# Bounds votes spread over 125 partitions, the order subtraction on VectorE, the middle-stage step ahead of its item's sums, and the second layer's first edge data loaded by GpSimd

## The edit

The parts that the text speaks of, from the diff:

- The item bounds are read as 125 rows of 5 (and 3 more of the next row), so `vote_bounds` works on `[125, 5]` tiles. The 625 first destinations are still read into one partition as well (`raw_bases`). There are five bound loads in place of three.
- The subtraction that finds falls in the order moves from GpSimd to the end of `vote_bounds` on VectorE. `passes_ready` is raised in `judge`.
- ScalarE and TensorE take the first layer's block step ahead of the item's own rows.
- GpSimd issues the loads of the second layer's first edge attributes and features after its last gather of the first layer; the synchronising queue no longer does so between the last blocks.

```diff
-        raw_bounds = scratch[0:1, 1563:1563 + 2 * NIT].bitcast(i32).rearrange("p (k i) -> p k i", k=2)
+        raw_bases = scratch[0:1, 0:NIT].bitcast(i32)
+        ends = scratch[0:1, 640:642]
+        raw_bounds = scratch[0:NBODY, 704:704 + 13].bitcast(i32)
+        bounds_f = scratch[0:NBODY, 720:728]
+        spans = scratch[0:NBODY, 736:751]
...
             sp.sem_inc(layers[1].turned, 1)
-            load_edges(layers[1], 0, 0)
-            load_feats(layers[1], 0, 0, 3)
+            sp.sem_inc(layers[1].meta_in, 3 * 16)
+            sp.sem_inc(layers[1].ef_in, 2 * PAIRS * 16)
             store_up(done, LAST * P)
             store_x1(done, (LAST + 1) * P)
-            load_feats(layers[1], 0, 3, 4)
             store_up(done + 1, (LAST + 1) * P)
-            load_feats(layers[1], 0, 4, 6)
             after(sp, sp_turn, x1_stored, 16 * (done + 1))
...
-            bounds = dst.rearrange("(a i e) -> a i e", a=1, e=G * P)
-            pool.dma_start(raw_bounds[:, 0, :], bounds[:, :, 0], allow_slow_non_contiguous=True).then_inc(bounds_in, 16)
-            pool.dma_start(raw_bounds[:, 1, :], bounds[:, :, G * P - 1],
+            edges = dst.rearrange("(r i e) -> r i e", i=BODY, e=G * P)
+            bases = dst.rearrange("(a i e) -> a i e", a=1, e=G * P)
+            pool.dma_start(raw_bases, bases[:, :, 0], allow_slow_non_contiguous=True).then_inc(bounds_in, 16)
+            pool.wait_ge(bounds_zeroed, 1)
+            pool.dma_start(raw_bounds[:, 0:BODY], edges[:, :, 0], allow_slow_non_contiguous=True
+                           ).then_inc(bounds_in, 16)
+            pool.dma_start(raw_bounds[0:NBODY - 1, BODY:BODY + 3], edges[1:NBODY, 0:3, 0],
+                           allow_slow_non_contiguous=True).then_inc(bounds_in, 16)
+            pool.dma_start(raw_bounds[:, BODY + 3:2 * BODY + 3], edges[:, :, G * P - 1],
...
-            pool.wait_ge(order_in, 16)
-            nc.gpsimd.tensor_tensor(falls, d1[:, 0:C1 - 1], d1[:, 1:C1], ALU.subtract).then_inc(fallen, 1)
...
+                if L.n == 1:
+                    pool.dma_start(raw_ea[0:MT], tiles(ea4)[0:MT, :]).then_inc(first_ea, 16)
+                    for i in range(2 * PAIRS):
+                        pool.dma_start(*feats(i, 0)).then_inc(first_ef, 16)
...
+                    if L.n == 0:
+
+                        after(pool, pool_turn, x1_out, p * NBODY * NSTS[0] + (NBODY - CH) * NSTS[0])
...
+                            if L.n == 0 and j in STEPS[0]:
+                                seq = n * BODY + j
+                                after(act, act_turn, L.added, p * (NIT + 1) + seq + 2)
+                                at = act.value_load(block_i[0:1, ds(seq + 1, 1)], min_val=0, max_val=NODES - 2 * P)
+                                step((p * NBODY + n) * NSTS[0] + STEPS[0].index(j), at)
                             after(act, act_turn, L.land[j], 16 * G * (p * NBODY + n) + 16 * G)
                             copy_picks(L, j, n + 1)
...
-                dve.wait_ge(bounds_in, 48)
-                link(v.tensor_tensor(small[0:P - 1, 1:2], d1[0:P - 1, C1 - 1:C1], small_i[0:P - 1, 1:2], ALU.is_gt))
-                link(v.tensor_scalar(base_f[:, 1:NIT + 1], raw_bounds[:, 0, :], float(CAP), None, ALU.min))
-                spans = scratch[0:1, 0:3 * NIT - 2]
-                v.tensor_tensor(spans[:, 0:NIT], raw_bounds[:, 1, :], base_f[:, 1:NIT + 1], ALU.subtract)
-                v.scalar_tensor_tensor(out=spans[:, NIT:2 * NIT - 1], in0=base_f[:, 2:NIT + 1], scalar=-1.0,
-                                       in1=base_f[:, 1:NIT], op0=ALU.add, op1=ALU.subtract)
-                v.scalar_tensor_tensor(out=spans[:, 2 * NIT + 1:3 * NIT - 2], in0=base_f[:, 4:NIT + 1],
-                                       scalar=float(W - P), in1=base_f[:, 1:NIT - 2], op0=ALU.add, op1=ALU.subtract)
-                v.tensor_scalar(spans[:, 2 * NIT - 1:2 * NIT], base_f[:, 1:2], float(P - W), None, ALU.subtract)
-                link(v.tensor_scalar(spans[:, 2 * NIT:2 * NIT + 1], base_f[:, NIT:NIT + 1], -1.0,
+                dve.wait_ge(bounds_in, 80)
+                v.tensor_tensor(small[0:P - 1, 1:2], d1[0:P - 1, C1 - 1:C1], small_i[0:P - 1, 1:2], ALU.is_gt)
+                v.tensor_scalar(bounds_f, raw_bounds[:, 0:BODY + 3], float(CAP), None, ALU.min)
+                link(v.tensor_scalar(base_f[:, 1:NIT + 1], raw_bases, float(CAP), None, ALU.min))
+                v.tensor_tensor(spans[:, 0:BODY], raw_bounds[:, BODY + 3:2 * BODY + 3], bounds_f[:, 0:BODY],
+                                ALU.subtract)
+                v.scalar_tensor_tensor(out=spans[:, BODY:2 * BODY], in0=bounds_f[:, 1:BODY + 1], scalar=-1.0,
+                                       in1=bounds_f[:, 0:BODY], op0=ALU.add, op1=ALU.subtract)
+                v.scalar_tensor_tensor(out=spans[:, 2 * BODY:3 * BODY], in0=bounds_f[:, 3:BODY + 3],
+                                       scalar=float(W - P), in1=bounds_f[:, 0:BODY], op0=ALU.add, op1=ALU.subtract)
+                v.tensor_scalar(ends[:, 0:1], base_f[:, 1:2], float(P - W), None, ALU.subtract)
+                link(v.tensor_scalar(ends[:, 1:2], base_f[:, NIT:NIT + 1], -1.0,
                                      float((LAST + 1) * P + W - 1), ALU.mult, ALU.add))
-                link(v.tensor_reduce(small[0:1, 2:3], spans, axis=AX.X, op=ALU.max))
-                link(v.tensor_scalar(small[0:1, 2:3], small[0:1, 2:3], W - 0.5, None, ALU.is_gt))
+                v.tensor_reduce(small[0:NBODY, 2:3], spans, axis=AX.X, op=ALU.max)
+                link(v.tensor_reduce(small[0:1, 3:4], ends, axis=AX.X, op=ALU.max))
+                link(v.tensor_scalar(small[0:NBODY, 2:4], small[0:NBODY, 2:4], W - 0.5, None, ALU.is_gt))
+                v.tensor_tensor(falls, d1[:, 0:C1 - 1], d1[:, 1:C1], ALU.subtract).then_inc(fallen, 1)
...
+                v.tensor_copy(small_i[:, 0:1], flag[:, 2:3]).then_inc(passes_ready, 1)
...
+                        if L.n == 1 and r in (0, 2):
+                            pe.wait_ge((first_ea, None, first_ef)[r], (16, None, 2 * PAIRS * 16)[r])
                         turn(L, p, 0, r)
...
+                                if j in STEPS[0]:
+                                    t = (p * NBODY + n) * NSTS[0] + STEPS[0].index(j)
+                                    linear(t)
+                                    turn_rows(t)
+                                    table_rows(t)
                                 pe.wait_ge(L.hot_ready, p * (NIT + 1) + seq + 2)
```

More of the change, by code:

```diff
@@ L60, in build_gnn @@
     LAST = NB - 2
+    ROW_LAST_MACRO = (LAST + 1) * P - (IM + 1) * W - 2 * P
+    assert ROW_LAST_MACRO >= (4 + 2 * NE8) * P
     h0_table = nc.dram_tensor("h0_table", (NODES, P), f32, kind="Internal").ap()
@@ L159, in build_gnn @@
         bounds_in = sem("bounds_in")
+        bounds_zeroed = sem("bounds_zeroed")
         fallen = sem("fallen")
@@ L181, in build_gnn @@
         up_done = sem("up_done"); up_out = sem("up_out"); x1_stored = sem("x1_stored"); up_stored = sem("up_stored")
+        first_ea = sem("first_ea"); first_ef = sem("first_ef")
         fin_staged = sem("fin_staged"); fin_x = sem("fin_x"); fin_ready = sem("fin_ready")
@@ L249, in build_gnn, with feats @@
                               Wov[MUL * (1 - k):MUL * (2 - k), :]))
+        tiles = lambda ap: (ap.rearrange("(t e) -> t e", e=P) if len(ap.shape) == 1 else
+                            ap.rearrange("(t e) c -> t (e c)", e=P))
+        def feats(i, macro):
+            items = ea8.rearrange("(i t b e) c -> i t b (e c)", b=16, e=8, t=G)
+            q, k = i // 2, i % 2
+            return (raw_ef[q:q + PAIRS * (IM - 1) + 1:PAIRS, :, k, :],
+                    items[ds(IM * macro, IM), min(2 * q + k, G - 1), :, :])
         block = ctx.enter_context(nc.Block())
@@ L263, in _ @@
             sp.dma_start(arena[0:TAIL, (NB - 1) * P:NB * P], x[(NB - 1) * P:N, :]).then_inc(x_in[-1], 16)
-            tiles = lambda ap: (ap.rearrange("(t e) -> t e", e=P) if len(ap.shape) == 1 else
-                                ap.rearrange("(t e) c -> t (e c)", e=P))
             edge_data = [[(raw_ends[:, 0, :], src), (raw_ends[:, 1, :], dst), (raw_w[:, :], ew)],
@@ L270, in load_feats @@
             def load_feats(L, macro, a, z):
-                items = ea8.rearrange("(i t b e) c -> i t b (e c)", b=16, e=8, t=G)
                 for i in range(a, z):
-                    q, k = i // 2, i % 2
-                    sp.dma_start(raw_ef[q:q + PAIRS * (IM - 1) + 1:PAIRS, :, k, :],
-                                 items[ds(IM * macro, IM), min(2 * q + k, G - 1), :, :]).then_inc(L.ef_in, 16)
+                    sp.dma_start(*feats(i, macro)).then_inc(L.ef_in, 16)
             def load_edges(L, prep, macro):
@@ L579, in walk_body @@
                                         copy_turned(L, p, m + 1, r)
[L580 to L584, removed]
                     with act.Fori(0, M) as m:
@@ L619, in link @@
                 dve.wait_ge(chain, links[0])
```

(6 more changed lines are left out.)

## The computation

```python
h = relu(layernorm(x))
x = x + segment_sum(edge_weight[:, None] * h[src], dst) @ W.T + b     # first layer
h = relu(layernorm(x))
# second layer: node_feats = h, s and v are its scalar and vector parts
s = s @ W_up_s / sqrt(32); v = einsum('nui,uw->nwi', v, W_up_v) / sqrt(32)
w0..w3 = split(silu(silu(edge_attr_8 @ A1 + b1) @ A2 + b2) @ A3)      # per edge
m = [ss*y_s*w0, sum_i(vs*y_v)/sqrt(3)*w3, ss*y_v*w1, vs*y_s*w2]       # ss, vs gathered by src; y = edge_attr_4
message = segment_sum(m, dst) / 10
x = x + [ms @ W_out_s, einsum(mv, W_out_v)] / sqrt(64)
```

## Where the time went without the edit

| what | us |
|---|---|
| median of 3 runs | 7978.54 (7978.1 to 7983.6) |
| the profiled execution's own time | 7979.39 |
| its span | 7977.6 |
| GpSimd busy | 5968.8 (75%) |
| TensorE matmul busy | 5972.6 (75%) |
| VectorE busy | 4218.6 (53%) |
| ScalarE busy | 3393.6 (43%) |
| first gather of the first layer starts | 78.83 |
| last gather of the first layer starts | 4006.48 |
| the two stores of the last table rows are issued | 4022.73 and 4026.20 |
| first gather of the second layer starts | 4029.88 |

### One profiled run, no edit

How to read it: one execution, slowest core, us unless ns; L and a number is a source line. 1 busy time by engine, 2 the same in 40 slices (tenths; PEclk the granted TensorE clock), 3 DMA queues, 4 the chain that set the end, 5 groups by cost and what they waited for, 6 DMA issues and landing times.

```text
span 7977.6 us, 172075 instructions
## 1 busy us (share of the span) xinstructions
PE 5972.6 (75%) x30832; PEld 5088.4 (64%) x30832; DVE 4218.6 (53%) x14890; ACT 3393.6 (43%) x10847; POOL 5968.8 (75%) x6263
## 2 busy tenths in 40 slices
PE   3666666666666666666688899889988988898898
PEld 3555555555555555555567777777777777777777
DVE  5333333333333333333356666666666766666666
ACT  2111111111111111111157677767767776777677
POOL 5777777777777777777767777777777777777777
PEclk9999999999999999999999999999999999999999
DMA  4222222222222222222222222222222222222222
GB/s 114 65 66 66 65 67 66 65 66 67 65 66 66 66 66 65 66 67 65 67 64 68 68 66 66 71 66 66 66 71 65 67 69 68 66 66 71 66 66 69
DMA packets 487411, 540.76 MB, mean 68 GB/s; under 512 B 188913, under 2 KB 381061, under 8 KB 487108
## 3 DMA queue, kind: packets, MB, share of 16 engines
q0 software_dynamic: 200128, 410.07, 19.9%
q1 hardware_dynamic: 286964, 127.59, 5.8%
q10 hardware_dynamic: 144, 1.60, 0.1%
HBM read 466.51 MB, written 72.26 MB: 68 GB/s over the span
## 4 chain that ended last, share of the span: by engine, by line
POOL 41%; issue 27%; PE 21%; ACT 4%; DMA 2%; POOLq 2%; ACTq 1%; DVE 1%; DVEq 0%; SPq 0%
POOL rows L416 41%; PE bank L1074 7%; PE bank L991 4%; PE bank L974 3%; PE bank L980 3%; ACT arena L425 2%; DMA rows<-up_table,picks 2%; POOLq L229 1%; PE bank L955 1%; PE bank L967 1%; ACTq L425 1%; PE bank L1016 1%; ACT scratch L500 1%; ACT arena L491 1%; DVE scratch L859 0%
## 5 line engine op out<-in xcount | busy, mean ns | idle before, releaser
L416 POOL DMA_INDIRECT rows<-h_table,picks x3125 | 2976.5, 952 | 1010.0 <-issue 1009.7
L416 POOL DMA_INDIRECT rows<-up_table,picks x3125 | 2972.5, 951 | 984.2 <-issue 926.3
L1057 PE MATMUL bank<-hot,rows 128*128 128x64 f32 x6250 | 1464.9, 421 | 900.7 <-DMA rows<-h_table,picks 882.8
L1057 PEld LDWEIGHTS bank<-hot,rows 128*128 128x128 f32 x6250 | 1384.3, 329 | 998.7 <-issue 941.6
L425 ACT ACTIVATE arena<-rows,arena 128x128 f32<-128x128 f32 x6250 | 1784.1, 363 | 40.8 <-issue 12.5
L1074 PEld LDWEIGHTS bank<-hot,scratch 128*128 128x128 f32 x12500 | 1630.6, 198 | 241.5 <-DVE scratch L859 108.7
L1074 PE MATMUL bank<-hot,scratch 128*128 128x64 f32 x12500 | 1608.2, 277 | 46.5 <-DVE scratch L859 46.2
L845 DVE TENSOR_REDUCE arena<-arena 128x64 f32<-128x192 f32 x1250 | 534.6, 428 | 933.5 <-ACT arena L425 921.6
L991 PE MATMUL bank<-a_pair,scratch 128*128 128x256 f32 (+1 forms) x3756 | 995.1, 375 | 0.0
L788 DVE TENSOR_TENSOR scratch<-bank,arena 128x128 f32<-128x128 f32 x376 | 109.6, 291 | 1670.4 <-PE bank L1004 1670.4
L425 ACT ACTIVATE picks<-src_t 128x5 int32 (+1 forms) x1255 | 256.0, 204 | 1568.0 <-DMA rows<-h_table,picks 1175.4
(11 more groups left out here) (121 smaller groups left out, 5087.5 us busy)
## 6 DMA issues: line engine op xcount, KB each, us to landing
rows<-h_table,picks POOLq DMA_INDIRECT x3125
rows<-up_table,picks POOLq DMA_INDIRECT x3125
up_table<-scratch SPq DMA_DIRECT2D x377, 64.0 KB
x_table<-scratch SPq DMA_DIRECT2D x376, 64.0 KB
arena<-in_edge_attr_dram SPq DMA_DIRECT2D x162, 100.0 KB
scratch<-x_table SPq DMA_DIRECT2D x251, 64.0 KB
out_dram<-arena SPq DMA_DIRECT2D x251, 64.0 KB
arena<-in_edge_attr_dram SPq DMA_DIRECT2D x27, 250.0 KB
```

The source lines that it names most:

```text
L416: pool.indirect_dma_start(out=rows[:, s, :], out_offset=None, in_=L.table[:, :], in_offset=bass.IndirectOffsetOnAxis(ap=picks[:, s:s + 1], ...
L1057: last = mm(b_sums[j][:, 0:W], rows[:, G * j + t, :], hot[:, third, t, :], start=t == 0, stop=t == G - 1)
```

## Timing with the edit

New time over old: 0.9958, so close to no change.

The changed kernel takes 7948.19 us (median of 6 runs, 7943.6 to 7951.84) against 7981.65 us before (6 runs, 7978.1 to 7983.6). The ratio is 0.9958 with a 95% interval of 0.9947 to 0.9968: 0.42% faster, where 0.11% was forecast and 7962 us was the low end of the range.

The account below looks back on a forecast made before the run. GpSimd's stream of gathers was taken to bound both layers. From 7978.5 us, 3 us less in the prologue and 5.7 us less between the layers gave 7970 us, a gain of 0.11%, with a range of 7962 to 7978 us.

Parts of the forecast that it names:

- The change touches neither their number nor their pace: Both layers' gather streams: 3125 gathers each, some 3930 us per layer, unchanged in count and pace.
- The prologue, forecast 3 us shorter: Ahead of the first gather (78.8 us): cheaper votes less later-landing loads, stores perhaps not following fully; counted as 3 us.
- the 4 us that were worked out for it: Prologue compute: 7 us back from votes and subtraction, against bounds loads landing 3 us later.
- 5.4 were expected: VectorE in the prologue: about 2 us for votes in 125 rows, about 3.4 us for the subtraction.
- the doubt that the stores might not follow: Prologue: the table's stores queue behind the weight loads and may not follow ScalarE fully.
- The turn between the layers, forecast 5.7 us shorter: Gap of 22.45 us between the layers: falls by 5.7 us to about 17 us, from two terms.
- That term: Between the layers: with the last block step taken ahead, VectorE's last addition comes about 4.3 us earlier.
- The other term: Between the layers: table stores no longer queue behind feature loads, another 1.4 us.
- The steps inside the first layer win nothing: First layer's moved block steps: no gain, since the gathers hide them.
- The rival to the slow side: First layer: moved step lengthens each of 3125 gathers by 5 ns, 16 us lost, 7986 us; no separate chance given.

## Review

### Why the prediction was wrong

**The main cause.** Before, GpSimd ran one tensor-tensor subtraction of 128x3124 integers in the prologue, over at 21 us. With that instruction there, each of the 6250 gathers issued later took about 5 to 6 ns more. Moved alone to VectorE, it brought the kernel from 7979.16 to 7946.89 us; with it left on GpSimd and the bounds loaded and voted on in 125 rows as in the change, the kernel took 7981.63 us. From start to start of a gather in the steady second layer it was 1256 ns in the four kernels that have the instruction on GpSimd (1255.7 to 1256.0) and 1250 in the three that don't (1250.2 to 1250.4). GpSimd's stream bounds both layers, so most of it shows in the time: with the subtraction alone moved, the first layer was 18.4 us shorter from its first to its last gather, and the second 13.8 us.

**The step that failed: "The change touches neither their number nor their pace".** The forecast counted the two streams of gathers as unchanged, some 3930 us each. Their number was unchanged, their pace was not: with the whole change they took 3917.05 and 3917.72 us, 10.6 and 15.6 us less, which is 26.2 of the 29.0 us won. It was taken as given that an engine's prologue leaves nothing behind in its loop thousands of microseconds later. No row of the profile before could have shown this, as it has no gather without that instruction ahead of it; but the bound engine was named rightly, and that each ns of a gather is 6.25 us in sum could have widened the low side of the range.

**The prologue, forecast 3 us shorter, was 1.4 us longer.** The first gather starts at 80.27 instead of 78.83 us. The compute side did get shorter, though by 1.3 us only and not by the 4 us that were worked out for it (7 us less for the votes, 3 us later landing of the bounds). The bounds, as single elements in five loads, land 4.4 us later (17.45 instead of 13.01), and the votes with the subtraction take 6.8 us instead of 12.5, where 5.4 were expected. The 12.5 us, read as VectorE's work, held 5.1 us of waiting for GpSimd's subtraction: with that alone moved the votes took 7.4 us. And the first gather waits for the table to be stored; the stores begin when the same queue has issued its weight loads, 1.0 us later than before, and then fill the DMA engines at some 280 GB/s until about 78 us. With the subtraction alone moved, ScalarE's last normalisation ended at 71.9 us, 1.7 us sooner than before, and the first gather started at 79.22, no sooner. The forecast named the doubt that the stores might not follow, and still counted a gain: the sign was wrong.

**The turn between the layers, forecast 5.7 us shorter, was 4.3 us shorter (23.40 to 19.06).** The mechanism was right: with the last block's step ahead of the last item's sums, VectorE adds these sums as soon as they are made. That term was mis-sized at 4.3 us: the last addition came 2.7 us sooner after the last gather, since TensorE now works on the step before it takes the last item's sums and begins these 4.3 us after the last gather's start (at 4001.63) and not 2.6 us. The other term, 1.4 us for a queue free of feature loads, is real by itself (with these loads alone moved to GpSimd the gap was 1.45 us shorter), but it is not added to the first: with the step alone moved the gap was 19.18 us, with the whole change 19.06, because with the step moved the feature loads start soon enough to be out of the store's way.

**"The steps inside the first layer win nothing"** held: with the step alone moved the pace there was 1257.1 ns, before 1257.3.

**The rival to the slow side** was that taking the step first shifts VectorE's work against the gathers and makes each of the first layer's gathers 5 ns longer, for 7986 us. With the step alone moved this did not happen. But part of it may be hidden in the sum: in the full change the pace of the first layer is 1253.9 ns, and 1251.3 where only the votes in rows and the subtraction's move were made, 2.6 ns x 3124 = 8 us. It lies in the gathers' own duration: 1270 of the 3125 took 951 ns or more in the full change, 177 in that other kernel, and 2374 before. That suggests that the subtraction's absence does not settle the first layer's pace by itself. These are single traces. It would explain why the full change (7948.19 us) is no faster than the moved subtraction alone (7946.89 us) in spite of the shorter gap; it was not isolated.

**The same work on the two engines, and beside each other.** The Trainium skill, GPSIMD Engine Reference, section Engine selection, gives elementwise work with two inputs to VectorE, as GpSimd is about 2x slower there; here the same subtraction took 5.61 us on GpSimd and 3.41 on VectorE, 1.65x, so the direction agrees and the factor is somewhat lower. Section Key points of the same page of the Trainium skill says that GpSimd shares its SBUF interfaces with VectorE and contends with VectorE's operations that have two SBUF inputs or use a two-port mode; the traces agree for two inputs: VectorE's subtraction of 625 elements on one partition took 5.87 us beside GpSimd's and 0.80 us once that was gone.

**What stays open.** What the tensor operation leaves behind in GpSimd is not shown, only that its presence costs the 5 to 6 ns. GpSimd's wait for the order data left the engine together with the subtraction and was not tried by itself. The fast kernels still run memsets, an iota and a select on GpSimd in the prologue; whether these cost anything is not known. It was not tried whether a small subtraction, of a single column, costs the same as the 5.6 us one, nor another kind of operation, nor the same operation at another time. The Trainium skill, Advanced Engine Details and Errata, section Sequencer Memory, gives GpSimd's cores an instruction cache of 16 KB; whether a routine once run there changes how the gather's own code is later fetched is a guess that no run here bears on.

### What to carry to other kernels

Where one engine's stream of thousands of like instructions bounds the kernel, divide its busy time by its count to a tenth of a ns in the two traces before looking for waits: here 3 to 6 ns on a gather of 950 ns were 26 of 29 us. Where GpSimd has a long run of indirect DMAs to issue, try moving its two-input tensor operations to VectorE, also those in the prologue, and try that change alone. And a shorter compute path ahead of a table store gains nothing while the stores that it feeds wait for their queue and then for the DMA engines; look at the queue's first store and at the DMA share there.

### What the runs showed of the hardware

One GpSimd tensor-tensor instruction of 5.6 us in the prologue went with 5.7 ns more from start to start of each indirect DMA of 128 rows for the rest of the program, 7.9 ms: 1256.0 against 1250.3 ns in the second layer, 1257 against 1251 in the first (1254 in the kernel with the whole change). The gather's own duration changed (950.5 to 945.5 ns in the second layer); the time between two gathers did not (in the first layer 304.8 ns on average, and 304.6 with the subtraction alone moved), so not all of GpSimd's time was stretched alike. Whether other GpSimd work slowed is not shown: its memset of 128x12672 took 10.65 us in both kernels but runs ahead of the subtraction, and six plain loads behind it took 5.71 us to issue with the subtraction on GpSimd and 5.68 us in the changed kernel, too close to tell.

A small VectorE operation beside that memset waited too, though it reads a single SBUF tensor: the conversion of 125x8 integers took 2.14 us in the changed kernel, from 17.52 to 19.66, where the memset ended at 19.63. In the kernel with the votes in rows and the subtraction left on GpSimd it started sooner and took 3.40 us, from 16.30 to 19.70, with the memset's end at 19.68.
